# Where VectorE takes the low half of chunk 5's gated values: behind the scan item and the row piece, or ahead of both

## The chip, the cores and the metric

The kernel runs on one core of a Trainium2 chip. The metric is the device time of one launch in microseconds (us); smaller is better. Every time below that is read from a trace is from one profiled execution.

## The reference, cut to what matters

The program is one block of a network. A layer norm feeds two branches, and their outputs are added to the input: a selective state-space scan, and a mixture of 8 experts of which each token uses 2.

```python
xn = _layernorm(x)                                   # x: 4 x 1024 x 512
# scan branch (shortened): u from a convolution, delta and B, C from u
deltaA = jnp.exp(jnp.einsum('bld,dn->lbdn', delta, A))      # n = 16 states
def step(h, inp):
    dA, dBu, c = inp
    h = dA * h + dBu
    return (h, jnp.einsum('bdn,bn->bd', h, c))
y = ys.transpose(1, 0, 2) + u * D
out = y * jax.nn.silu(r)                             # then out @ W_out + xs
# expert branch: tokens sorted by expert, hidden width 1792
h = jax.lax.ragged_dot(x_rep_sort, w1, group_sizes)
h = jax.nn.silu(h) * jax.lax.ragged_dot(x_rep_sort, w3, group_sizes)
out_sort = jax.lax.ragged_dot(h, w2, group_sizes)
```

## The kernel before

The first part (layer norm, routing, convolution and projections) runs to about 770 us, the last (output projection and the sum of the experts' outputs) from about 3070 us. Between them stands `experts_and_scan`, which the change touches. It runs the experts' matrix products and the scan side by side, in steps.

A **step** takes one tile of 256 token slots through one half of an expert: 896 of the 1792 hidden columns, as 7 chunks of 128 (f = 0 to 6). For every chunk TensorE does `up(k, f)` (24 matmuls into the PSUM tile `ph`: the w1 and w3 products) and later `down(k, f)` (6 matmuls into `po`: the w2 product). Each float32 product is made of three, from a high and a low half of either factor, so the halves have to be made first: ScalarE writes the high half with a copy (`w_hi`, `x_hi`, `h_hi`), VectorE the low half with a subtraction (`w_lo`, `x_lo`, `h_lo`).

The nonlinearity of a chunk goes through two engines: ScalarE's `tanh` (L1139), VectorE's `gate` (L1253) and `value` (L1258), ScalarE's `hidden_hi` (L1144, `h_hi`), VectorE's `hidden_lo` (L1263, `h_lo`). `down(k, f)` waits for `h_lo` of its chunk. The order on TensorE is written out by hand as the list `ORDER`; its end is up 6, down 3, down 4, down 5, next up 0, down 6, next up 1, next up 2, where "next" is the following step. Next up 0 waits for the following tile's `x_lo` (`turned`, L1247, two instructions of one half each; up 0 starts with the first half), which waits for ScalarE's `x_hi` (L1133).

Beside this, VectorE carries the scan. In each of the 64 scan steps it does 8 **scan items** (`scan_one`): two products with B (L1277), four scans (L1281), two products with C (L1284), about 2.3 us each, dealt out behind the chunks by `STEPS`: two behind chunk 0, one behind each other chunk. It also gates a **row piece** of an earlier row of the scan (`gate_piece`, L1291), which GpSimd loads by two transfers at L1016 and L1017 and stores at L1027. Six further steps at the end are **plain**: they have no scan item and no row piece.

The weights of an expert half are split once and kept for all its tiles. VectorE's part is `split` (L1237, `w_lo`), 7 per half: the first three stand in chunks 4 to 6 of the step ahead, the other four in chunks 0 to 3 of the half's own first step, which is called the **fresh step** here. In the text, the step ahead of a fresh one is the **step ahead**; a fresh step and its step ahead are a **pair**.

All engines' queues are in order. On VectorE, chunk 5 of a scan step stood so: gate 5, low half 4, value 5, the split (in the step ahead only), the scan item, the row piece; then, with chunk 6, low half 5, `turned`, gate 6, value 6, low half 6.

Of the kernel before, what the change touches and what calls it, by code (L numbers as in the profile page):

```python
# [45 lines left out]
NF = MH // P // 2  # L46
# [723 lines left out]
def experts_and_scan(nc, t, d):  # L770
# [24 lines left out]
    with ExitStack() as ctx:  # L795
# [63 lines left out]
        def meta(eng, what, k, most):  # L859
            return eng.value_load(t.meta[0:1, what, ds(k + 1, 1)], min_val=0, max_val=most)  # L860
# [361 lines left out]
        def _(eng):  # L1222
# [12 lines left out]
            def split(k, f):  # L1235
                eng.wait_ge(whi_done, k * NF + f + 1 + 1)
                eng.tensor_tensor(wlo[f][:, :], raw[f % WR][:, :], whi[f][:, :].bitcast(F32), ALU.subtract).then_inc(w_ready, 1)  # L1237

            def kept(k, f, count):

                eng.wait_ge(w_ready, k * NF + f + 1)
                eng.sem_inc(w_ready, count)

            def turned(k):
                for i in range(2):
                    eng.wait_ge(xhi_ready, k * 2 + i + 1)
                    eng.tensor_tensor(xlo[:, 2 * i:2 * i + 2, :].rearrange("p c n -> p (c n)"), px[i][:, :],  # L1247
                                      xhi[:, 2 * i:2 * i + 2, :].rearrange("p c n -> p (c n)").bitcast(F32),
                                      ALU.subtract).then_inc(xT_ready, 1)

            def gate(k, f):
                eng.wait_ge(tanh_done, k * NF + f + 1)
                eng.scalar_tensor_tensor(out=hid[RING3[f]][:, :], in0=hid[RING3[f]][:, :], scalar=1.0,  # L1253
                                         in1=ph[RING4[f]][:, 0:SLOTS], op0=ALU.add, op1=ALU.mult).then_inc(gate_step, 1)

            def value(k, f):
                eng.wait_ge(gate_step, k * NF + f + 1)
                eng.scalar_tensor_tensor(out=hid[RING3[f]][:, :], in0=hid[RING3[f]][:, :], scalar=0.5,  # L1258
                                         in1=ph[RING4[f]][:, SLOTS:2 * SLOTS], op0=ALU.mult, op1=ALU.mult).then_inc(val_done, 1)

            def hidden_lo(k, f):
                eng.wait_ge(hhi_done, k * NF + f + 1)
                eng.tensor_tensor(hlo[RING4[f]][:, :], hid[RING3[f]][:, :], hhi[RING4[f]][:, :].bitcast(F32),  # L1263
                                  ALU.subtract).then_inc(hid_done, 1)

            def scan_one(scan, n):
                row, r, j = scan
                kind, i, c = SCAN[n]
                m = row * GROUP + j
                at = m * NS + NS  # L1270
                need = lambda *key: eng.wait_ge(scan_step, at + done[key])
                if kind == "p":
                    if i == 0:
                        eng.wait_ge(row_in, row * 32 + 32)
                    eng.wait_ge(bc_in[i], m * 16 + 16)
                    eng.wait_ge(h_free[i], m + 1)
                    ins = eng.tensor_tensor(hs[i][:, :, :], du[:, :, :], bcast(bc[i][:, 0:1, :], [P, 2, SEQ]), ALU.mult)  # L1277
                elif kind == "s":
                    need("p", i, 0)
                    eng.wait_ge(dA_ready, m * 4 + i * 2 + c + 1)  # L1280
                    ins = eng.tensor_tensor_scan(hs[i][:, c, :], dA[i][:, c, :], hs[i][:, c, :], 0.0, ALU.mult, ALU.add)  # L1281
                else:
                    need("s", i, 1)
                    ins = eng.tensor_tensor(hs[i][:, :, :], hs[i][:, :, :], bcast(bc[i][:, 1:2, :], [P, 2, SEQ]), ALU.mult)  # L1284
                ins.then_inc(scan_step, 1)

            def gate_piece(k):

                eng.wait_ge(y_in, k * 32 + 32)
                flat = lambda v: v[:, :, :].rearrange("p c n -> p (c n)")  # L1290
                eng.scalar_tensor_tensor(out=flat(y_piece), in0=flat(y_piece), scalar=0.5, in1=flat(sr_piece),  # L1291
                                         op0=ALU.mult, op1=ALU.mult).then_inc(y_final, 1)
# [8 lines left out]
            def body(k, scan):  # L1301
                def chunks(fs, fresh):
                    for f in fs:
                        if f == NF - 1:
                            hidden_lo(k, f - 1)
                            turned(k + 1)
                        gate(k, f)
                        if 0 < f < NF - 1:
                            hidden_lo(k, f - 1)
                        value(k, f)  # L1310
                        if f == NF - 1:
                            hidden_lo(k, f)
                        if fresh:
                            if f + AHEAD < NF:
                                split(k, f + AHEAD)
                            else:
                                split(k + 1, f + AHEAD - NF)
                        if scan is not None:
                            for n in range(sum(STEPS[:f]), sum(STEPS[:f + 1])):
                                scan_one(scan, n)  # L1320
                            if f == NF - 2:
                                gate_piece(k)

                def work(fresh):
                    if not fresh:
                        kept(k, AHEAD, NF - AHEAD)
                    chunks(range(NF - AHEAD), fresh)
                    then = meta(eng, 1, k + 1, 2)
                    with eng.If(then > 0):
                        chunks(range(NF - AHEAD, NF), True)  # L1330
                    with eng.Else():
                        kept(k + 1, 0, AHEAD)
                        chunks(range(NF - AHEAD, NF), False)

                fresh = meta(eng, 5, k, 2)
                with eng.If(fresh > 0):
                    work(True)
                with eng.Else():
                    work(False)
# [215 lines left out]
```

## Time and profile before

| what | us |
|---|---|
| median of 3 runs | 3225.59 (3221.18 to 3225.8) |
| the profiled execution: its own time | 3224.85 |
| the profiled execution: its span, first to last instruction | 3223.4 |
| TensorE matmul (PE) busy | 2984.4, 93% of the span |
| VectorE (DVE) busy | 2333.2, 72% |
| ScalarE (ACT) busy | 1111.6, 34% |
| GpSimd (POOL) busy | 792.3, 25% |

The trace calls TensorE's matmuls PE and its weight loads PEld. In a row of the timeline stand the start in us, the duration in us, the engine, the line of the program, the operation, the tile written and the tiles read, shape and count; in square brackets the idle time of the engine ahead of it and what ended that. Consecutive instructions overlap: the distance from start to start, and not the duration, is what an instruction costs its engine. A row of windows has the stretch, its length, the busy time of PE, PEld, DVE, ACT and POOL with counts, the granted share of TensorE's clock (1.00 is 2.4 GHz, 0.50 is 1.2 GHz), the share of the DMA engines and GB/s.

### The profile page before, as it was taken

The numbers are of one execution on the slowest core, as the hardware profiler recorded it, in microseconds if no ns is written. First come the engines' busy times: TensorE is split into PE (matmuls) and PEld (weight loads), VectorE is DVE, ScalarE is ACT, GpSimd is POOL, SyncE is SP. The second block draws the span as 40 slices with busy tenths as digits, with TensorE's granted clock in tenths as the row PEclk, the third lists the DMA queues.
The fourth block names the chain that finished last, engine by engine and source line by source line (L and its number), as shares of the span: only waits on it lengthen the run. The fifth ranks groups of instructions, "written<-read, shape, count | busy, mean of one in ns | idle before, by whom it ended". The sixth has DMA issues, their size and how long they took to land. (4 is left out here: it accounts for less than half of the span.)

```text
span 3223.4 us, 61672 instructions
## 1 busy us (share of the span) xinstructions
PE 2984.4 (93%) x18320; PEld 2566.9 (80%) x18321; DVE 2333.2 (72%) x3059; ACT 1111.6 (34%) x1914; POOL 792.3 (25%) x827
## 2 busy tenths in 40 slices
PE   4789999993999999999999999999999999999889
PEld 2367768662998988888988889898989898889845
DVE  3324543526898989899898998989898989954234
ACT  1212231313343434344344343434343434433200
POOL 0007100000323232322332323232323232321144
PEclk8899999996999999999999999999999999999989
DMA  6522323215687968978889796979787987862199
GB/s 242 203 85 80 117 74 115 91 59 189 177 241 197 247 181 235 244 201 239 216 221 247 197 239 178 265 179 243 205 239 179 240 248 198 234 191 85 33 318 320
DMA packets 305246, 619.96 MB, mean 192 GB/s; under 512 B 27540, under 2 KB 175508, under 8 KB 269240
## 3 DMA queue, kind: packets, MB, share of 16 engines
q0 software_dynamic: 63088, 260.20, 35.6%
q1 hardware_dynamic: 229064, 334.16, 30.9%
q10 hardware_dynamic: 13056, 25.17, 2.0%
q8 instruction: 14, 0.23, 0.0%
q14 instruction: 24, 0.20, 0.0%
HBM read 364.54 MB, written 254.89 MB: 192 GB/s over the span
## 5 line engine op out<-in xcount | busy, mean ns | idle before, releaser
L1078 PE MATMUL ph<-x_hi,w_hi 128*128 128x256 f32 x3944 | 1125.8, 285 | 11.0 <-DVE w_lo L1237 5.4
L1078 PE MATMUL ph<-x_lo,w_hi 128*128 128x256 f32 x3944 | 1118.2, 284 | 0.0
L1078 PE MATMUL ph<-x_hi,w_lo 128*128 128x256 f32 x3944 | 1118.0, 283 | 0.0
L1078 PEld LDWEIGHTS ph<-x_hi,w_hi 128*128 128x128 f32 x3944 | 758.3, 192 | 33.0 <-issue 8.4
L1078 PEld LDWEIGHTS ph<-x_lo,w_hi 128*128 128x128 f32 x3944 | 758.4, 192 | 10.3
L1078 PEld LDWEIGHTS ph<-x_hi,w_lo 128*128 128x128 f32 x3944 | 758.0, 192 | 0.0
L1281 DVE TENSOR_TENSOR_SCAN h_states<-dA,h_states 128x1024 f32<-128x1024 f32 x256 | 585.5, 2287 | 8.3
L1092 PE MATMUL po<-w_hi,h_hi 128*128 128x512 f32 x980 | 393.6, 402 | 79.2 <-DVE h_lo L1263 79.1
L1144 ACT ACTIVATE h_hi<-hidden 128x256 fp32r<-128x256 f32 x490 | 203.4, 415 | 716.5 <-DVE hidden L1258 711.4
L1092 PE MATMUL po<-w_lo,h_hi 128*128 128x512 f32 x980 | 388.0, 396 | 0.0
L1092 PE MATMUL po<-w_hi,h_lo 128*128 128x512 f32 x980 | 384.3, 392 | 0.0
L1253 DVE SCALAR_TENSOR_TENSOR hidden<-hidden,ph 128x256 f32<-128x256 f32 x490 | 201.0, 410 | 171.2 <-ACT hidden L1139 168.7
L1139 ACT ACTIVATE hidden<-ph 128x256 f32<-128x256 f32 x491 | 185.9, 379 | 399.5 <-PE ph L1078 355.7
L1277 DVE TENSOR_TENSOR h_states<-du_b,bc 128x2048 f32<-128x2048 f32 x128 | 292.9, 2288 | 28.5 <-POOLq L1000 26.3
L1155 ACT ACTIVATE dA<-delta_b,A 128x1024 f32<-128x1024 f32 x256 | 286.5, 1143 | 74.7 <-issue 72.1
L1284 DVE TENSOR_TENSOR h_states<-h_states,bc 128x2048 f32<-128x2048 f32 x128 | 292.7, 2287 | 0.0
L1092 PEld LDWEIGHTS po<-w_hi,h_hi 128*128 128x128 f32 x980 | 185.9, 190 | 127.0 <-DVE h_lo L1263 95.8
L962 POOL DMA_INDIRECT xg<-xn_d,ids_now x144 | 246.9, 1715 | 82.7 <-POOL ids_now L958 60.7
L1263 DVE TENSOR_TENSOR h_lo<-hidden,h_hi 128x256 fp32r<-128x256 f32 x490 | 206.0, 420 | 36.3 <-ACT h_hi L1144 36.3
L958 POOL COPY ids_now<-ids 128x2 uint32 x72 | 62.7, 870 | 674.3 <-issue 435.3
L1237 DVE TENSOR_TENSOR w_lo<-w_raw,w_hi 128x1536 fp32r<-128x1536 f32 x112 | 196.6, 1757 | 31.5 <-ACT w_hi L1121 31.3
L1092 PEld LDWEIGHTS po<-w_hi,h_lo 128*128 128x128 f32 x980 | 185.4, 189 | 41.9
(193 smaller groups left out, 3686.8 us busy)
## 6 DMA issues: line engine op xcount, KB each, us to landing
bc<-bc_d SPq DMA_DIRECT2D x130, 1024.0 KB, 6.6
ud_d<-h_states POOLq DMA_DIRECT2D x128, 1024.0 KB, 10.3
w_raw<-in_w SPq DMA_DIRECT2D x336, 256.0 KB, 7.6
ys_d<-og POOLq DMA_DIRECT2D x70, 512.0 KB, 6.4
xin<-in_x SPq DMA_DIRECT2D x8, 1024.0 KB, 9.3
xn_d<-xno ACTq DMA_DIRECT2D x8, 1024.0 KB, 9.9
xnT_d<-xnT ACTq DMA_DIRECT2D x8, 1024.0 KB, 8.4
xn_b<-xnT_d SPq DMA_DIRECT2D x4, 2048.0 KB, 9.2
```

The costliest lines, as they stand in the source:

```text
L962: eng.indirect_dma_start(out=xg[:, s, :], out_offset=None, in_=d["xn"], in_offset=bass.IndirectOffsetOnAxis(ap=idc[:, s:s + 1], axis=0)).t ...
L1078: last = eng.matmul(ph[RING4[f]][:, n * SLOTS:(n + 1) * SLOTS], w[f][:, at:at + P], x[:, c, :], start=(n == 0 and c == 0 and p == 0), stop ...
L1092: last = eng.matmul(po[s][:, :], h[RING4[f]][:, s * P:(s + 1) * P], w[f][:, 2 * DM:3 * DM], start=(f == 0 and p == 0), stop=(f == NF - 1 a ...
L1139: eng.activation(hid[RING3[f]][:, :], ph[RING4[f]][:, 0:SLOTS], ACT.Tanh, scale=0.5).then_inc(tanh_done, 1)
L1144: eng.activation(hhi[RING4[f]][:, :], hid[RING3[f]][:, :], ACT.Copy).then_inc(hhi_done, 1)
L1155: eng.activation(dA[i][:, c, :], delta[:, c, :], ACT.Exp, scale=t.A[:, ds((r * 2 + c) * NST + j * 2 + i, 1)]).then_inc(dA_ready, 1)
L1237: eng.tensor_tensor(wlo[f][:, :], raw[f % WR][:, :], whi[f][:, :].bitcast(F32), ALU.subtract).then_inc(w_ready, 1)
L1253: eng.scalar_tensor_tensor(out=hid[RING3[f]][:, :], in0=hid[RING3[f]][:, :], scalar=1.0, in1=ph[RING4[f]][:, 0:SLOTS], op0=ALU.add, op1=AL ...
L1263: eng.tensor_tensor(hlo[RING4[f]][:, :], hid[RING3[f]][:, :], hhi[RING4[f]][:, :].bitcast(F32), ALU.subtract).then_inc(hid_done, 1)
L1277: ins = eng.tensor_tensor(hs[i][:, :, :], du[:, :, :], bcast(bc[i][:, 0:1, :], [P, 2, SEQ]), ALU.mult)
L1281: ins = eng.tensor_tensor_scan(hs[i][:, c, :], dA[i][:, c, :], hs[i][:, c, :], 0.0, ALU.mult, ALU.add)
L1284: ins = eng.tensor_tensor(hs[i][:, :, :], hs[i][:, :, :], bcast(bc[i][:, 1:2, :], [P, 2, SEQ]), ALU.mult)
```

## The change

Two lines of VectorE's program change places. In chunk 5 of a scan step the row piece's gate and low half 5 now stand right behind value 5; the split (where there is one) and the scan item follow, and then `turned`. In a plain step, low half 5 stands right behind value 5 without a row piece between. The instructions are the same ones, in the same number, and no other engine's program changes.

```diff
                     for f in fs:
                         if f == NF - 1:
-                            hidden_lo(k, f - 1)
                             turned(k + 1)
                         gate(k, f)
                         if 0 < f < NF - 1:
                             hidden_lo(k, f - 1)
                         value(k, f)
-                        if f == NF - 1:
+                        if f == NF - 2 and scan is not None:
+                            gate_piece(k)
+                        if f >= NF - 2:
                             hidden_lo(k, f)
...
                         if scan is not None:
                             for n in range(sum(STEPS[:f]), sum(STEPS[:f + 1])):
                                 scan_one(scan, n)
-                            if f == NF - 2:
-                                gate_piece(k)
```

On VectorE, in chunk 5 of the step ahead (`w_lo1` is the split for the fresh step's chunk 1, `hidden2` and `h_lo1` are chunk 5's gated values and their low half; ISA and REGISTER_ALU rows set up a wait or an address):

```order
 L1258 SCALAR_TENSOR_TENSOR hidden2<-hidden2,ph1 128x256
-L1236 REGISTER_ALU
-L1237 TENSOR_TENSOR w_lo1<-w_raw1,w_hi1 128x1536
-L1280 REGISTER_ALU
-L1281 SCALAR_TENSOR_TENSOR h_states1<-dA1,h_states1 128x1024
 L1289 ISA
 L1291 SCALAR_TENSOR_TENSOR y_piece<-y_piece,sr_now 128x256
 L1263 TENSOR_TENSOR h_lo1<-hidden2,h_hi1 128x256
+L1236 REGISTER_ALU
+L1237 TENSOR_TENSOR w_lo1<-w_raw1,w_hi1 128x1536
+L1280 REGISTER_ALU
+L1281 SCALAR_TENSOR_TENSOR h_states1<-dA1,h_states1 128x1024
```

The split and the scan item have moved from ahead of the row piece and the low half to behind both.

On VectorE, in chunk 5 of a step that has no split there (a fresh step's tail is one of these), to the start of `turned`:

```order
 L1263 TENSOR_TENSOR h_lo0<-hidden1,h_hi0 128x256
 L1258 SCALAR_TENSOR_TENSOR hidden2<-hidden2,ph1 128x256
-L1280 REGISTER_ALU
-L1281 SCALAR_TENSOR_TENSOR h_states1<-dA1,h_states1 128x1024
 L1289 ISA
 L1291 SCALAR_TENSOR_TENSOR y_piece<-y_piece,sr_now 128x256
 L1263 TENSOR_TENSOR h_lo1<-hidden2,h_hi1 128x256
+L1280 REGISTER_ALU
+L1281 SCALAR_TENSOR_TENSOR h_states1<-dA1,h_states1 128x1024
 L1246 ISA
 L1247 TENSOR_TENSOR x_lo<-px0,x_hi 128x512
```

The scan item, which stood between value 5 and the row piece, now stands between low half 5 and the next tile's `x_lo`.

## Rows read from the trace of the kernel before

**Rows 1.** TensorE's waits over the whole span: total us, times, longest us

```profile
PE po L1092 <- DVE h_lo L1263: 79.1, 45, 3.1
```

**Rows 2.** Windows, transpose to transpose: a kept step, a step ahead's, a fresh step's tail

```profile
1452.24:1482.90 30.66, 30.66 (x220) 28.85 (x219) 25.92 (x33) 11.13 (x21) 9.08 (x8) 1.00 0.80 211
1482.90:1516.38 33.48, 31.51 (x220) 28.76 (x219) 31.99 (x34) 18.73 (x27) 7.29 (x10) 1.00 1.00 295
1516.38:1551.02 34.64, 31.52 (x220) 28.61 (x219) 33.92 (x40) 13.85 (x26) 9.67 (x11) 1.00 0.75 181
```

**Rows 3.** Timeline of a fresh step's tail, all engines

```profile
1527.63 0.41 DVE L1258 SCALAR_TENSOR_TENSOR hidden<-hidden,ph 128x256 f32<-128x256 f32 x1
...
1527.96 2.28 DVE L1281 TENSOR_TENSOR_SCAN h_states<-dA,h_states 128x1024 f32<-128x1024 f32 x1
1528.08 0.42 ACT L1144 ACTIVATE h_hi<-hidden 128x256 fp32r<-128x256 f32 x1 [2.49 <-DVE hidden L1258]
...
1529.03 0.39 PE L1092 MATMUL po<-w_hi,h_lo 128*128 128x512 f32 x1
...
1530.16 0.40 DVE L1291 SCALAR_TENSOR_TENSOR y_piece<-y_piece,sr_now 128x256 f32<-128x256 f32 x1
1530.48 0.42 DVE L1263 TENSOR_TENSOR h_lo<-hidden,h_hi 128x256 fp32r<-128x256 f32 x1
1530.82 1.28 DVE L1247 TENSOR_TENSOR x_lo<-px,x_hi 128x512 fp32r<-128x512 f32 x2
...
1530.95 0.50 PE L1092 MATMUL po<-w_hi,h_hi 128*128 128x512 f32 x1 [1.53 <-DVE h_lo L1263]
...
1532.46 0.28 PE L1078 MATMUL ph<-x_hi,w_hi 128*128 128x256 f32 x1
...
1533.37 0.43 DVE L1263 TENSOR_TENSOR h_lo<-hidden,h_hi 128x256 fp32r<-128x256 f32 x1 [0.48 <-ACT h_hi L1144]
```

**Rows 4.** Timeline of a kept step's tail: VectorE's x_lo, TensorE's next up 0

```profile
1559.90 0.69 DVE L1247 TENSOR_TENSOR x_lo<-px,x_hi 128x512 fp32r<-128x512 f32 x1 [0.59 <-ACT x_hi L1133]
...
1563.12 0.28 PE L1078 MATMUL ph<-x_hi,w_hi 128*128 128x256 f32 x1
```

**Rows 5.** Timeline of TensorE in a fresh step: the first matmuls behind a wait

```profile
1511.99 0.39 PE L1078 MATMUL ph<-x_hi,w_hi 128*128 128x256 f32 x1 [0.27 <-DVE w_lo L1237]
1512.22 0.28 PE L1078 MATMUL ph<-x_lo,w_hi 128*128 128x256 f32 x1
1512.34 0.28 PE L1078 MATMUL ph<-x_hi,w_lo 128*128 128x256 f32 x1
```

**Rows 6.** Timeline of a step ahead: chunk 1's split, and down 5

```profile
1490.84 1.75 DVE L1237 TENSOR_TENSOR w_lo<-w_raw,w_hi 128x1536 fp32r<-128x1536 f32 x1
...
1495.51 0.50 PE L1092 MATMUL po<-w_hi,h_hi 128*128 128x512 f32 x1 [1.70 <-DVE h_lo L1263]
```

**Rows 7.** Timeline of another step ahead, where the split waits for ScalarE

```profile
1099.28 0.42 DVE L1258 SCALAR_TENSOR_TENSOR hidden<-hidden,ph 128x256 f32<-128x256 f32 x1
...
1100.40 0.40 ACT L1144 ACTIVATE h_hi<-hidden 128x256 fp32r<-128x256 f32 x1
...
1100.53 1.76 DVE L1237 TENSOR_TENSOR w_lo<-w_raw,w_hi 128x1536 fp32r<-128x1536 f32 x1 [0.83 <-ACT w_hi L1121]
```

**Rows 8.** A pair with a fall of TensorE's clock: the window, then chunk 3's split

```profile
945.00:948.00 3.00, 3.00 (x9) 2.44 (x9) 2.48 (x6) 0.42 (x1) 0.00 (x0) 0.50 1.00 278
...
951.17 1.48 ACT L1121 ACTIVATE w_hi<-w_raw 128x1536 fp32r<-128x1536 f32 x1
...
952.69 1.76 DVE L1237 TENSOR_TENSOR w_lo<-w_raw,w_hi 128x1536 fp32r<-128x1536 f32 x1 [0.49 <-ACT w_hi L1121]
```

**Rows 9.** The row piece: its second load's issue, and landings of its store (L1027)

```profile
1483.32 0.71 POOL L1017 DMA_DIRECT2D sr_now<-sr_d  x1
...
DMA to landing us min/median/max: 2.2/4.0/6.1
```

**Rows 10.** TensorE in the plain steps, 2860 to 3060 us, grouped by line

```profile
L1092 PE MATMUL po<-w_hi,h_hi 128*128 128x512 f32 x86 | 33.9, 394 | 0.0
```

## The prediction

> **What bounds the kernel now.** I read the list of waits first, since the change alters only when low half 5 is ready, and that can reach the time only through TensorE's wait for it. TensorE waits 79.1 us for low halves in all, 45 times, at most 3.1 us at once [rows 1]. That is the most the change could give; the question is how much of it is behind low half 5 and nothing else.
>
> The windows from one transpose of tokens to the next say where the waits are. In a step that keeps its weights and is followed by another such step, TensorE is busy for all of its 30.66 us and VectorE for 25.92 [rows 2]: TensorE bounds it and never waits. 35 of the 64 scan steps have no split at all. In the window that holds a step ahead's tail VectorE is busy for 31.99 of 33.48 us, in the one that holds the fresh step's tail for 33.92 of 34.64 [rows 2]: there VectorE bounds the pair, and TensorE waits for what VectorE makes. So I need the chain through VectorE in pairs, of which the scan steps have 14, and one fresh step more at the start, without a step ahead.
>
> The timeline of a fresh step's tail shows the end of that chain. Value 5 starts at 1527.63, the scan item at 1527.96, the row piece at 1530.16, low half 5 at 1530.48 and the next tile's x_lo at 1530.82 [rows 3]. TensorE's last matmul of down 4 starts at 1529.03; down 5 waits 1.53 us and starts at 1530.95, next up 0 at 1532.46 [rows 3]. Low half 4 is waited for as well (the rest of the 45 waits), and the change leaves it where it is.
>
> **The change, part by part.** *Low half 5 goes ahead of the scan item.* ScalarE's h_hi of chunk 5 runs from 1528.08 to 1528.50 in any case, as value 5 is not moved [rows 3]. Low half 5 can follow at about 1528.53 (0.03 for the hand-over, an estimate; from low half 5's end, 1530.90, to TensorE's start, 1530.95, it is 0.05 [rows 3]), end near 1528.95, and be there before down 4 is through at about 1529.27 (1529.03 and a spacing of 0.23). So down 5 follows down 4 without a wait: 1.53 us are gone at that place, in all pairs.
>
> *What is late next.* Next up 0 needs x_lo, and that still stands behind the scan item. Were VectorE no later than before, the first half of x_lo would run from 1530.82 for 0.69 us [rows 3, 4] to 1531.51, and TensorE could start at 1531.56 instead of 1532.46: 0.90 us. Down 5 is done at 1530.66, so TensorE waits anew, and a start behind a wait costs it 0.11 us: the second matmul comes 0.23 us behind the first, the third 0.12 behind the second [rows 5]. Left: 0.79 us.
>
> *What VectorE pays.* Before, the scan item covered the time that ScalarE takes for h_hi. Now only the row piece does, which takes 0.32 from start to start (1530.16 to 1530.48). Started at 1527.96, it would let go at 1528.28, and low half 5 starts at 1528.53: 0.25 us of new idle time, after which the scan item, x_lo and all behind them come 0.25 later. The other end: low half 6, which follows its value with nothing between, waits 0.48 [rows 3]; less 0.32 that is 0.16. I take 0.25, from this place itself. Queued behind that wait are, in the step ahead, chunk 1's split, the scan item and x_lo.
>
> *In a fresh step* the two make 0.79 - 0.25 = 0.54 us. That stays: the kept steps behind it have no wait on TensorE, and VectorE has some 4 us to spare in each [rows 2].
>
> *In a step ahead* low half 5 stood behind a split and the scan item, and TensorE waited 1.70 us for it in the case shown [rows 6], 1.17 to 3.08 in the 14. That TensorE gains there is worth nothing by itself, for in the fresh step that follows it waits for VectorE again (0.27 for chunk 4's split [rows 5]). What counts of a step ahead is only by how much VectorE comes out of it later:
> - In 6 of the 14 pairs neither the split in chunk 5 nor the one in the fresh step's chunk 0 waits (as at 1490.84 [rows 6]). VectorE is 0.25 later, and 0.25 more in the fresh step: 0.79 - 0.50 = 0.29 a pair, 1.7 us.
> - In 4 pairs the split of chunk 5 waits 0.76 to 0.87 us for ScalarE's w_hi, and h_hi of chunk 5 stands behind that on ScalarE: 1100.40 to 1100.80 [rows 7]. Low half 5 would now start at 1100.83 and the split at 1101.16, where before it started at 1100.53 and had the row piece and low half 5 (0.65) behind the scan item. x_lo: 1101.16 against 1100.53 + 0.65 = 1101.18, so no change. 0.54 a pair, 2.2 us.
> - In 4 pairs TensorE's clock stood at 0.50, which is 1.2 GHz, as down 5 ended its wait, next up 0 ran late, and with it tanh 0 and w_hi, for which chunk 3's split waited 0.46 to 0.49 us [rows 8]. With next up 0 some half a microsecond earlier w_hi comes sooner, VectorE arrives 0.25 later, and the wait is gone: 0.49 - 0.25 = 0.24 gained there. 0.79 + 0.24 - 0.25 = 0.78 a pair, 3.1 us.
>
> With the one fresh step at the start (0.54) that is 0.5 + 1.7 + 2.2 + 3.1 = 7.5 us.
>
> *Kept steps:* nothing. VectorE waits 0.59 us for x_hi ahead of x_lo there, which covers the 0.25, and TensorE's next up 0 comes at 1563.12, 2.5 us after the first half of x_lo is done [rows 4]. *Plain steps:* nothing; TensorE has no wait for a low half there [rows 10].
>
> *The row piece* is gated earlier, by 2.2 us, or 3.9 in a step ahead. Its second load is issued at 1483.32 [rows 9], and the gate would stand at 1490.84 [rows 6], 7.5 us on. The landing of the loads has no row. The nearest is the store of the same 128 KB, 2.2 to 6.1 us from its issue [rows 9]; so I take no wait, and keep its price as a rival. GpSimd's store waits for a gate that comes earlier, and its bc and weight loads follow VectorE's steps by 0.25 to 0.9 us at the most; nothing waited for them in a fresh step.
>
> **The sum.** The profiled execution took 3224.85 us, the median is 3225.59, so the profile is no outlier. 3225.6 - 7.5 = **3218.1 us**, or 0.23% less. A measurement of this kernel can tell about 0.2% from no change, 6.5 us, so the line between faster and same is at 3219.1.
>
> **The rivals.**
> - *VectorE pays in full everywhere.* If the waits for w_hi do not swallow the 0.25, every pair gives 0.29: 0.5 + 14 x 0.29 = 4.6 us, 3221.0. For it: 6 of 14 pairs are so already. Against it: the rows of the other 8.
> - *It pays less.* With 0.16 for 0.25 and no charge for the new start, the four kinds give 0.74, 0.58, 0.74 and 1.07: 0.7 + 3.5 + 3.0 + 4.3 = 11.5, 3214.1. Against it: the three rows of the start behind a wait.
> - *The clock falls in more pairs.* TensorE's idle time in a step ahead moves from in front of down 5 to in front of next up 0 and hardly shrinks. A fall made VectorE wait some 0.49 us [rows 8]; in the 10 pairs without one that is 4.9 us, so 3223.0. The Trainium skill, TensorE: Matmul & The Clock Gate, Part 1, says that the throttled state is the default and that activity releases it, which would make any longer idle stretch a risk. The trace agrees in part: the clock fell behind a wait of 3.08 us, but in other pairs not behind 2.8.
> - *The whole gap closes.* The Trainium skill, Perfetto Trace Analysis, Optimization Strategy, advises to find the gaps of the busiest engine, to see what they wait for and to make that start sooner. As a mechanism of this kernel: if next up 0 could follow down 5 at once, the 1.53 us would come back in all 15 fresh steps, 23 us, 3202.6. Against it stands x_lo behind the scan item [rows 3].
> - *Slower: the row piece is not there yet.* In a step ahead the load shares the DMA engines with the weights, at a share of 1.00 [rows 2]. If it took 9 us, the gate would hold up VectorE's queue, low half, split and scan item, by 1.5 us in each of the 14 pairs: 7.5 - 21 = -13.5, so 3239. It turns slower than before from about 0.55 us of such a wait in each pair. Against it: 6.1 us at most for the store.
>
> **How the numbers follow.** Forecast 57% (3215.5 to 3220), VectorE in full 22%, clock 8%, pays less 6%, row piece 4%, whole gap 3%. Faster by over 0.2% are about five sixths of the forecast, the third small case and the whole gap: 48 + 6 + 3 = 57%. Same: 9 + 22 + 8 = 39%. Slower: 4%. The range leaves out the whole gap, the row piece and the far end of the others: 3213 to 3223.
>
> **What would show it.** In the trace after: down 5 starts within 0.3 us of down 4's end in all pairs; a new wait of TensorE for x_lo (L1247) of some 1.1 us in a fresh step's tail stands in its place; low half 5 waits for h_hi some 0.2 us; the row piece waits for nothing in pairs; windows of kept steps stay at 30.66, the fresh step's tail falls from 34.64 to about 34.1 to 34.4. Wrong if next up 0 starts less than 0.3 us earlier against the low half 4 ahead of it, if VectorE idles more than 0.3 us at low half 5, or if the clock falls in more than 6 of the pairs.

## The result, and the profile after

The kernel after takes **3193.86 us** (median of 4 runs, 3190.39 to 3198.23) against 3224.97 of the kernel before in the same comparison: ratio 0.9906, interval 0.9889 to 0.9924, or 31 us less. The prediction had the sign right, with 7.5 us of gain; the time lies far below its range. The profiled execution took 3190.39 us, its span is 3188.9.

Waits over the whole span, first of the kernel after, then of the kernel before (who waited, for whom: total us, times, longest us):

```profile
PE po L1092 <- DVE h_lo L1263: 30.0, 28, 1.5
PE ph L1078 <- DVE x_lo L1247: 17.5, 15, 1.2
DVE w_lo L1237 <- ACT w_hi L1121: 8.9, 7, 6.6
DVE h_states L1277 <- POOLq L1000: 3.4, 7, 0.7
ACT w_hi L1121 <- DMA w_raw<-in_w: 10.2, 8, 6.0
```

```profile
DVE w_lo L1237 <- ACT w_hi L1121: 31.3, 28, 5.5
DVE h_states L1277 <- POOLq L1000: 26.3, 40, 3.0
ACT w_hi L1121 <- DMA w_raw<-in_w: 52.4, 30, 4.9
```

TensorE's waits for low halves fell from 79.1 us [rows 1] to 30.0, and the foreseen new wait for x_lo is there, 1.17 us in each of 15 fresh steps. Not foreseen are the other three: VectorE hardly waits for ScalarE's `w_hi` any more, ScalarE hardly for the weights' transfers, and the scan's first item (L1277) hardly for GpSimd.

The windows of the kernel after that answer to [rows 2], transpose to transpose (a kept step, a step ahead's, a fresh step's tail):

```profile
1440.12:1470.80 30.68, 30.68 (x220) 28.88 (x219) 26.84 (x34) 12.36 (x23) 8.41 (x9) 1.00 0.80 210
1470.80:1502.41 31.61, 31.18 (x220) 28.83 (x219) 30.78 (x34) 17.53 (x26) 10.72 (x9) 1.00 1.00 287
1502.41:1536.67 34.26, 31.52 (x220) 28.63 (x219) 33.43 (x39) 13.80 (x26) 8.82 (x10) 1.00 0.75 186
```

A kept step is as long as before. The fresh tail is 0.38 us shorter here, 0.28 in the mean of 15. The step ahead is 1.87 us shorter here; over all 14 the mean went from 34.25 to 31.99 us, which is 31.6 us in sum and nearly the whole gain. In none of the pairs does the clock fall any more (4 before).

The fresh step's tail after, which answers to [rows 3]:

```profile
1513.63 0.41 DVE L1258 SCALAR_TENSOR_TENSOR hidden<-hidden,ph 128x256 f32<-128x256 f32 x1
...
1513.96 0.41 DVE L1291 SCALAR_TENSOR_TENSOR y_piece<-y_piece,sr_now 128x256 f32<-128x256 f32 x1
1514.08 0.42 ACT L1144 ACTIVATE h_hi<-hidden 128x256 fp32r<-128x256 f32 x1 [2.49 <-DVE hidden L1258]
...
1514.53 0.43 DVE L1263 TENSOR_TENSOR h_lo<-hidden,h_hi 128x256 fp32r<-128x256 f32 x1
1514.87 2.28 DVE L1281 TENSOR_TENSOR_SCAN h_states<-dA,h_states 128x1024 f32<-128x1024 f32 x1
...
1516.41 0.39 PE L1092 MATMUL po<-w_hi,h_lo 128*128 128x512 f32 x1
1517.07 1.26 DVE L1247 TENSOR_TENSOR x_lo<-px,x_hi 128x512 fp32r<-128x512 f32 x2
1517.96 0.38 PE L1078 MATMUL ph<-x_hi,w_hi 128*128 128x256 f32 x1 [1.16 <-DVE x_lo L1247]
```

This tail is as the prediction drew it: low half 5 stands 0.90 us behind value 5, down 5 runs through without a wait (its last matmul at 1516.41), and next up 0 waits 1.16 us for x_lo behind the scan item.

**Where the rest comes from: GpSimd's queue in the kept steps.** First the kernel before in a kept step's tail, then the kernel after, at the same place in the step; GpSimd (POOL) is issuing the second gather of the next tile's tokens (L962), and behind it the first add into the row store (L994):

```profile
1457.60 2.28 DVE L1281 TENSOR_TENSOR_SCAN h_states<-dA,h_states 128x1024 f32<-128x1024 f32 x1
...
1457.92 2.76 POOL L962 DMA_INDIRECT xg<-xn_d,ids_now  x1 [0.31 <-issue]
...
1460.67 1.04 POOL L994 DMA_DIRECT2D ud_d<-h_states  x1
```

```profile
1445.54 1.20 POOL L962 DMA_INDIRECT xg<-xn_d,ids_now  x1 [0.30 <-issue]
...
1446.38 2.29 DVE L1281 TENSOR_TENSOR_SCAN h_states<-dA,h_states 128x1024 f32<-128x1024 f32 x1
1446.73 1.05 POOL L994 DMA_DIRECT2D ud_d<-h_states  x1
```

Before, VectorE's scan item of chunk 5 started just ahead of the gather's issue, and the issue took 2.76 us and ended 0.80 us behind the scan item. After, the row piece and low half 5 stand ahead of the scan item, the issue is nearly through when that starts, and takes 1.20. In the kernel before, between 800 and 2860 us, 54 issues of gathers took about 1.03 us and 74 took over 1.15, up to 4.87; every one of the 74 ends 0.8 to 0.9 us behind the end of a scan item (49) or of a split (25) of VectorE. The lines' own rows, before and after (min/median/max in ns):

```profile
L962 POOL DMA_INDIRECT xg<-xn_d,ids_now x144: 944/1311/4872, 762.9 to 3034.1; - x144
```

```profile
L962 POOL DMA_INDIRECT xg<-xn_d,ids_now x144: 949/1029/2478, 763.2 to 2997.9; - x144
```

The Trainium skill states the rule on its page SBUF — State Buffer, section SBUF: two separate sides: VectorE and GpSimd share one pair of ports, held as an exclusive lock for a whole instruction, and a VectorE operation with two SBUF inputs holds it against a GpSimd operation that reads SBUF. The rows agree: scan item and split have two such inputs, and the gather reads its row numbers from `ids_now` in SBUF. The add, which reads no numbers, is not held: at 1446.73 its issue of 1.05 us lies inside the scan item.

GpSimd's queue is serial, so a gather that is through sooner moves all that follows. Mean start in a kept window, in us after its transpose: first add 8.44 before, 6.73 after; second add 18.74 before, 16.91 after. The step ahead follows a kept step, and its weight loads (SPq) begin some 13 us ahead of its transpose. The kernel before and the kernel after there: GpSimd's second add (1 MB) and output store (L976, 512 KB), the second w2 piece that the SP queue issues, then the `w_hi` and `w_lo` of the split in chunk 4:

```profile
1471.07 0.96 POOL L994 DMA_DIRECT2D ud_d<-h_states  x1
...
1473.13 5.88 SPq L888 DMA_DIRECT2D w_raw<-in_w  x1
...
1479.33 0.73 POOL L976 DMA_DIRECT2D ys_d<-og  x1 [7.30 <-issue]
...
1484.47 1.49 ACT L1121 ACTIVATE w_hi<-w_raw 128x1536 fp32r<-128x1536 f32 x1 [0.72 <-DMA w_raw<-in_w]
1485.99 1.76 DVE L1237 TENSOR_TENSOR w_lo<-w_raw,w_hi 128x1536 fp32r<-128x1536 f32 x1 [0.81 <-ACT w_hi L1121]
```

```profile
1456.32 0.96 POOL L994 DMA_DIRECT2D ud_d<-h_states  x1
...
1462.81 2.11 SPq L888 DMA_DIRECT2D w_raw<-in_w  x1
...
1464.75 0.73 POOL L976 DMA_DIRECT2D ys_d<-og  x1 [7.47 <-issue]
...
1469.85 1.48 ACT L1121 ACTIVATE w_hi<-w_raw 128x1536 fp32r<-128x1536 f32 x1
1471.76 1.75 DVE L1237 TENSOR_TENSOR w_lo<-w_raw,w_hi 128x1536 fp32r<-128x1536 f32 x1
```

Against the step's transpose (1482.90 and 1470.80) the add moved from -11.8 to -14.5 us, the split from +3.1 to +1.0; the 5.88 us in which the SP queue stood on one issue are 2.1, and ScalarE and VectorE wait for nothing. The means of the 14 pairs say the same. The weight loads begin at the same place in both kernels, 12.9 us ahead of the transpose in the mean, but the weights for the split in chunk 4 are complete 1.77 us behind the transpose before and 1.11 us ahead of it after. The add itself took 10.6 us from issue to landing before, and 8.4 after. From the rows that is the theory, called *queue* below: **the scan item's place frees GpSimd's gather, GpSimd's transfers move out of the weight loads, and the split waits of the steps ahead go.** Its rival, *direct*: TensorE or VectorE gain from the early low half itself. The experiments are to tell which.

### The profile page after: what moved, and what is told of

It is laid out like the page before. It is cut to its first block and busy times, and to the rows that moved or that the text cites. A ratio compares the mean times of both kernels' runs of the same rounds, so it can differ in the third digit from the quotient of the medians.

```text
span 3188.9 us, 61672 instructions
## 1 busy us (share of the span) xinstructions
PE 2976.8 (93%) x18320; PEld 2562.7 (80%) x18321; DVE 2334.0 (73%) x3059; ACT 1112.4 (35%) x1914; POOL 758.3 (24%) x827
## 5 line engine op out<-in xcount | busy, mean ns | idle before, releaser
L1253 DVE SCALAR_TENSOR_TENSOR hidden<-hidden,ph 128x256 f32<-128x256 f32 x490 | 200.2, 408 | 177.2 <-ACT hidden L1139 177.2
L1277 DVE TENSOR_TENSOR h_states<-du_b,bc 128x2048 f32<-128x2048 f32 x128 | 292.4, 2284 | 5.0 <-POOLq L1000 3.4
L958 POOL COPY ids_now<-ids 128x2 uint32 x72 | 101.5, 1410 | 760.4 <-issue 435.0
L435 PE MATMUL front<-xn_hi,conv_hi 128*128 128x512 f32 x512 | 203.9, 398 | 8.3 <-DVE xn_lo L559 8.3
L1258 DVE SCALAR_TENSOR_TENSOR hidden<-hidden,ph 128x256 f32<-128x256 f32 x490 | 203.5, 415 | 4.8
```

The lines of the kernel that those rows point to most:

```text
L435: last = eng.matmul(o[:, :], w[:, k, c, m * P:(m + 1) * P], x[:, c, h * HALF + k:h * HALF + k + HALF], start=(k == 0 and c == 0 and p == 0 ...
```

## The experiments

Medians in us; ratio to the kernel before in the same comparison, with its interval; VectorE's waits for `w_hi` per step ahead, and the mean start of the second add of the last kept step, in us ahead of the step ahead's transpose.

| kernel | median | ratio | waits for w_hi | second add |
|---|---|---|---|---|
| before | 3221.1 to 3225.0 | 1 | 1.70 | 12.2 |
| after | 3193.86 | 0.9906 (0.9889, 0.9924) | 0.04 | 14.3 |
| kept_only | 3193.28 | 0.9905 (0.9888, 0.9921) | 0.45 | 14.2 |
| pairs_only | 3216.70 | 0.9980 (0.9971, 0.9990) | 1.22 | 12.4 |
| kept_lo5_late | 3201.29 | 0.9936 (0.9916, 0.9956) | 0.92 | 13.9 |
| after_held | 3255.58 | 1.0099 (1.0082, 1.0116) | 1.11 | 10.8 |
| kept_held | 3226.59 | 1.0016 (1.0002, 1.0030) | 2.25 | 13.4 |
| before_add_first | 3286.42 | 1.0194 (1.0177, 1.0211) | 6.40 | 15.9 |
| kept_add_first | 3221.53 | 1.0000 (0.9990, 1.0010) | 1.36 | 12.1 |
| last_kept_add_first | 3228.47 | 1.0025 (1.0015, 1.0034) | 2.78 | 15.6 |
| ys_behind | 3234.31 | 1.0036 (1.0022, 1.0050) | 0.58 | 11.6 |
| add_first_ys_behind | 3226.10 | 1.0019 (1.0006, 1.0032) | 0.67 | 15.1 |
| kept_fresh | 3195.67 | 0.9921 (0.9905, 0.9938) | 0.84 | 13.9 |
| fresh_x_lo_first | 3180.78 | 0.9878 (0.9850, 0.9907) | 1.23 | 13.5 |
| fresh_tail_first | 3175.09 | 0.9857 (0.9837, 0.9878) | 0.70 | 13.9 |
| fresh_tail_add_first | 3207.31 | 0.9957 (0.9942, 0.9971) | 2.84 | 15.7 |
| fresh_tail_ys_behind | 3229.76 | 1.0024 (1.0014, 1.0033) | 0.26 | 12.8 |

**Which steps carry the gain: `kept_only` and `pairs_only`.** The new order as a choice, `new`, true in kept tails alone, or in the tails of steps ahead and fresh steps alone:

```diff
                         if f == NF - 1:
-                            hidden_lo(k, f - 1)
+                            if not new:
+                                hidden_lo(k, f - 1)
                             turned(k + 1)
...
                         value(k, f)
+                        if f == NF - 2 and new:
+                            gate_piece(k)
+                            hidden_lo(k, f)
...
-                            if f == NF - 2:
+                            if f == NF - 2 and not new:
                                 gate_piece(k)
```

> The new order stands in the kept steps alone (no split in the step); steps ahead and fresh steps keep the old one. Theory P (GpSimd): in a kept step VectorE's scan item of chunk 5 stood on top of GpSimd's second gather, which took some 2.8 us to issue instead of 1.0 to 1.2, and with it GpSimd's following 1 MB transfer into ud_d came 1.8 us later; moved, everything that GpSimd sends is earlier, the DMA engines are free sooner for the weights of the step ahead, and VectorE's waits for w_hi there (some 22 us in all) go. P expects 20 to 28 us less than before, 3197 to 3205. Theory D (direct): TensorE's wait for low half 5 in pairs is what was worth the time; TensorE never waits in a kept step, so D expects 3225, no change.

> The complement: the new order in steps ahead and fresh steps alone, the old one in kept steps. P expects the blind forecast's sum for the pairs, 5 to 10 us less than before, 3215 to 3220, with VectorE's waits for w_hi in chunk 4 of the step ahead still there. D expects all of the 31 us, 3194.

The kept steps, in which TensorE waits for nothing in either kernel, give all of the gain, 31.2 us, more than *queue* had expected (28 at most); the pairs, which the prediction was about, give 7.75 us. VectorE's waits in the profile of kept_only, then of pairs_only:

```profile
DVE w_lo L1237 <- ACT w_hi L1121: 14.9, 14, 6.6
DVE h_states L1277 <- POOLq L1000: 0.2, 1, 0.2
```

```profile
DVE w_lo L1237 <- ACT w_hi L1121: 24.9, 21, 5.7
DVE h_states L1277 <- POOLq L1000: 19.2, 29, 3.1
```

So the step ahead gains from what is done in the steps ahead of it. The two parts don't add up in the medians: 31.2 and 7.75 apart, 31.1 together. The profiled spans (3193.0 of kept_only, 3188.9 of after) do differ by 4.1, not far from the fresh tails' 0.38 x 15 = 5.7; intervals of 11 us can't decide that.

**The scan item's place, or the early low half: `kept_lo5_late`.** kept_only, where the low half in the new place goes into a spare buffer that nobody reads:

```diff
+            def spare_lo(k, f):
+                eng.wait_ge(hhi_done, k * NF + f + 1)
+                eng.tensor_tensor(spare[:, :], hid[RING3[f]][:, :], hhi[RING4[f]][:, :].bitcast(F32), ALU.subtract)
...
-                            if not new:
-                                hidden_lo(k, f - 1)
+                            hidden_lo(k, f - 1)
...
                             gate_piece(k)
-                            hidden_lo(k, f)
+                            spare_lo(k, f)
```

> New order in kept steps alone (3193.3), but the low half 5 that TensorE gets is back in its old place behind the scan item; in its new place stands one more low half 5 that goes into a spare buffer and that nobody reads (0.33 us more of VectorE in each kept step). So the scan item starts as late as in the changed kernel, and TensorE gets low half 5 as late as before or later. If the place of the scan item against GpSimd's gather makes the gain: 3191 to 3199, second gathers of kept steps about 1.2 us. If an early low half 5 makes it: 3219 to 3228.

TensorE gets low half 5 later than before, and 20.6 of the 31 us are there, a little short of what *queue* expected (2.3 us over its upper end). So the early low half is not the cause. The row piece has moved, too, but nobody waits for it: GpSimd's store of it starts at least 3.6 us behind its gate in every step of the kernel before, held in 58 of 64 by the first add's landing:

```profile
POOL yg_d L1027 <- DMA ud_d<-h_states: 557.0, 58, 12.8
```

The scan item's place is left as the cause. The second gathers of kept windows take 1.2 us in the mean, 2.7 before. The gain is 10.6 us smaller than that of kept_only. In the profiles most of the difference stands in the steps ahead (32.38 us for 31.96), where the weights of chunk 4's split come late in 6 of the 14 (0.5 to 2.1 us behind the transpose); why they do so there no run tells.

**GpSimd's queue later, VectorE's order new: `after_held` and `kept_held`.** after_held is the kernel after, kept_held is kept_only; the first add waits for chunk 5's scan item, in kept_held only in some steps:

```diff
-                eng.wait_ge(scan_step, m * NS + NS + done["q", i, 0])
+                eng.wait_ge(scan_step, m * NS + NS + (done["s", 1, 1] if i == 0 else done["q", i, 0]))
```

```diff
+                with eng.If(next_fresh + later_fresh < 1):
+                    eng.wait_ge(scan_step, k * NS + NS + done["s", 1, 1])
+                    eng.sem_inc(pool_sync, 1)
                 add_y(row, k, 0)
```

> The changed kernel, with one wait of GpSimd moved: its first transfer into ud_d of a step waits until VectorE's scan item of chunk 5 is done (it waited for the product with C of chunk 2), so it is issued some 8.6 us after the transposes in a kept step, about as in the kernel before, without any load on the port. VectorE, ScalarE and TensorE are untouched. P expects most of the gain to be lost: 3208 to 3220. D expects 3194, as GpSimd is on nobody's path.

> The run that has the new order in kept steps alone (3193.3), with one thing more: in kept windows GpSimd's first add waits until the scan item of chunk 5 is done, which brings it back to 8.5 to 11 us after the transpose, where it stood before the change (8.4). VectorE's order is the new one. If GpSimd's early add carries the gain, the gain is lost: 3218 to 3240, and w_hi waits of 1 us or more per step ahead are back. If VectorE's order itself does, 3190 to 3198.

Both lose the whole gain though VectorE has the new order, after_held far more than was expected. The dose was too large: the held add starts 10.6 to 11.2 us after the transpose in kept windows and 15 in the pairs (before: 8.4 and 6.6). And the condition in kept_held is one step off: it holds the add in the fresh tail and the kept steps behind it, and not in the last kept step. VectorE's waits in kept_held:

```profile
DVE h_states L1282 <- POOLq L1000: 75.2, 39, 5.5
DVE w_lo L1242 <- ACT w_hi L1126: 40.0, 27, 6.5
```

So GpSimd's queue can cost 30 us and more by itself. These runs don't show that it was late by just the price of the gain.

**GpSimd's queue earlier, VectorE's order old: `before_add_first`, `kept_add_first`, `last_kept_add_first`.** In all steps, in the same steps as kept_held (the same slip), and in the one kept step ahead of a step ahead. The edits of the first and the last; kept_add_first has the last one's with the condition of kept_held:

```diff
+                add_y(row, k, 0)
                 eng.wait_ge(xg_turned, k + 2)
                 eng.sem_inc(pool_sync, 1)
                 gather(k + 2)
                 with eng.If(k > 0):
                     stored(k - 1)
-                add_y(row, k, 0)
                 added(k, 0)
```

```diff
+                with eng.If(later_fresh > 0):
+                    add_y(row, k, 0)
                 gather(k + 2)
...
-                add_y(row, k, 0)
+                with eng.If(later_fresh < 1):
+                    add_y(row, k, 0)
```

> The kernel before, with VectorE's old order, and GpSimd's first transfer into ud_d issued ahead of the step's gather instead of behind it: some 7 us earlier, however long the gather's issue takes. P expects at least the gain of the earlier transfer, 20 us or more below before, 3205 or less. D expects 3225.

> The kernel before with VectorE's order untouched; only GpSimd's queue changes, and only in steps whose next two steps load no weights at once (the kept windows): there the first add into the row store is issued ahead of the two gathers instead of behind them, so it starts about 2 us after the transpose instead of 8.4. In steps ahead and fresh steps the gathers stay first, unlike the run that moved the add everywhere. If the gain of the changed kernel is that GpSimd's adds of the kept steps come early enough to be out of the way of the weight loads of the step ahead, this gives most of it without touching VectorE: 3195 to 3208, VectorE's waits for w_hi in steps ahead fall from 1.7 us to under 0.5, the second add comes before 16.9 us after the transpose. If VectorE's own order in the kept steps makes the gain, the time stays at 3219 to 3228.

> The kernel before with VectorE's order untouched. GpSimd's first add is issued ahead of the two gathers in one step only of each group: the last kept step ahead of a step ahead. (The run kept_add_first, by a condition that is one step off, had done this in fresh steps and in the first kept steps, and not in that last one.) If what counts is when the add of the last kept step's second state comes against the weight loads of the step ahead, it now comes some 15.7 us ahead of the step ahead's transpose instead of 12.2 (14.3 in the changed kernel): VectorE's waits for w_hi fall from 1.7 us a step ahead to under 0.3, the windows of steps ahead from 34.3 to 32 to 32.5, and the time to 3192 to 3203, with VectorE's order the old one. If the gain needs VectorE's order, 3219 to 3228 and waits for w_hi over 1 us.

*Queue*, in the form that an earlier add is a better one, falls here. kept_add_first leaves the last kept step's second add where it was (12.1 us ahead), and the time, too. In before_add_first that add starts 15.9 us ahead; the step ahead's own first add now starts 2.3 us ahead of the transpose, in the midst of the weight loads, and VectorE waits 6.4 us per step ahead. In last_kept_add_first the second add is as early as was meant, and the waits are longer than before. One reason is in the landings: started 15.6 us ahead, the add takes 10.6 us and is done 5.0 us ahead of the transpose, no sooner than in the kernel after, where it starts 14.3 us ahead and is done at 5.9. GpSimd in a kept step's end there (the transpose is at 1486.09), and VectorE's waits of the whole run:

```profile
1470.27 0.97 POOL L994 DMA_DIRECT2D ud_d<-h_states  x1 [3.06 <-DVE h_states L1288]
1477.26 0.73 POOL L976 DMA_DIRECT2D ys_d<-og  x1 [6.01 <-ACT og L1166]
```

```profile
DVE w_lo L1241 <- ACT w_hi L1125: 46.5, 27, 5.4
```

The output store moved, too: 8.8 us ahead of the transpose, against 6.1 after and 3.6 before, by the rows above, so it runs ahead of the weights of chunks 1 and 2. Where that store is added to what stands there, in 7 of the 14 pairs, the windows of steps ahead are 35.6 to 38.1 us long, in the 7 others, where it only writes, 31.8 to 33.7. So the theory has to be put so: **the weights wait for all that GpSimd has queued by then, the add and the store.**

One pair of this run is the nearest to a direct test. There the last kept step's first add lands some 5 us later than in most pairs, beside loads for the next row, and so the second add starts 13.7 us ahead of the transpose (at 2359.91) and the store 5.7, much as in the kernel after, with VectorE's order the old one. The add lands after 8.5 us, VectorE's split in chunk 4 waits 0.1 us, and the window is as short as in the kernel after. (Another pair, with the add at 14.5 but the store still at 8.6, has the longest window of the run, 38.1 us.) The add, the store and the window:

```profile
2346.24 0.97 POOL L994 DMA_DIRECT2D ud_d<-h_states  x1
...
2354.20 0.73 POOL L976 DMA_DIRECT2D ys_d<-og  x1 [6.99 <-issue]
```

```profile
2359.91:2391.72 31.81, 31.47 (x219) 28.75 (x218) 31.01 (x34) 18.41 (x26) 9.76 (x8) 1.00 1.03 299
```

**That form tested: `ys_behind` and `add_first_ys_behind`.** The output store behind the loads of the row piece, in the kernel before, and in last_kept_add_first:

```diff
                 with eng.If(k > 0):
-                    outputs(k - 1)
                     added(k - 1, 1)
                 eng.dma_start(y_piece[:, :, :], before_piece("ud", row, j)).then_inc(y_in, 16)
                 eng.dma_start(sr_piece[:, :, :], before_piece("sr", row, j)).then_inc(y_in, 16)
+                with eng.If(k > 0):
+                    outputs(k - 1)
```

> The kernel before with VectorE's order and GpSimd's adds untouched; GpSimd's store of the output tile, which stood ahead of the loads of the row piece, stands behind them, so that in a step ahead it is issued about 1 us after the transpose instead of 3.6 us ahead of it, when most of the weights of chunks 3, 0, 1 and 2 have been loaded. If what GpSimd has queued during the weight loads delays them: VectorE's waits for w_hi in steps ahead fall from 1.7 us to 0.5 to 1.1, the time to 3200 to 3214. If the output store does not matter to the weights: 3219 to 3228.

> As last_kept_add_first (3228.5; VectorE's order the old one), with the output store behind the row piece's loads, too. So the add lies early (15.6 us ahead of the transpose) and the store late (about 5.5 us ahead instead of 8.8). If GpSimd's traffic during the weight loads makes the waits for w_hi: they fall from 2.8 us a step ahead to under 0.5, and the time to 3192 to 3205. If not: 3222 to 3232.

The waits for `w_hi` fall, from 1.70 to 0.58 us a step ahead as expected, and from 2.78 to 0.67 (expected: under 0.5), with VectorE's order the old one. In add_first_ys_behind the weights themselves come sooner: ScalarE's `w_hi` in chunk 4 starts 0.43 us behind the transpose, 2.15 in last_kept_add_first. So GpSimd's traffic does hold up the weights. In ys_behind it starts at 1.39 for 1.88, so part of that fall is only VectorE coming later itself. The times, which were expected to fall, rise or hardly move, for the store now delays what is behind it in the queue. VectorE's waits in ys_behind:

```profile
DVE h_states L1278 <- POOLq L1000: 70.1, 52, 9.2
DVE w_lo L1238 <- ACT w_hi L1122: 15.4, 19, 5.3
```

The first add of the step ahead starts 12.6 us after its transpose instead of 6.6, and the scan's next first item, which needs the add's buffer, waits 70.1 us in all instead of 26.3. GpSimd's queue is bounded from both sides: by VectorE's scan behind, and by the weight loads ahead. What the change does in the kept steps, taking idle time out of that queue, helps both; to move its entries about helped one and cost the other in these runs.

**Faster orders: `kept_fresh`, `fresh_x_lo_first`, `fresh_tail_first`, and two with GpSimd changed.** kept_fresh has the new order in kept and fresh tails, the old one in steps ahead. fresh_x_lo_first then brings x_lo and chunk 6 ahead of chunk 5's scan item in fresh tails. fresh_tail_first does so with all three scan items:

```diff
+                def fresh_tail():
...
+                    gate(k, 4)
+                    hidden_lo(k, 3)
+                    value(k, 4)
+                    gate_piece(k)
+                    hidden_lo(k, 4)
+                    gate(k, 5)
+                    value(k, 5)
+                    hidden_lo(k, 5)
+                    turned(k + 1)
+                    gate(k, 6)
+                    value(k, 6)
+                    hidden_lo(k, 6)
+                    items(4, 5, 6)
```

> New order in kept steps and in fresh tails, old order in steps ahead. If the fresh tails' gain (0.39 us in each of 15) and the kept steps' gain add up and the step ahead loses 0.55 us by the new order, as the windows of the runs so far say: 3185 to 3190. If the step ahead's 0.55 us comes from the fresh tail ahead of it or from GpSimd, 3192 to 3198 as in the changed kernel.

> As the run before it, and in fresh tails the next tile's x_lo, gate, value and low half of chunk 6 stand ahead of the scan item of chunk 5. TensorE's new wait for x_lo there (1.16 us in each of 15 fresh steps) goes, unless x_lo then waits for ScalarE's x_hi: x_hi is there 12.6 to 13.1 us after the transpose, x_lo would start at 12.6 instead of 14.7. If it holds, 1.1 us in 15 places less than the run before: 3168 to 3174, fresh windows 33.1. If VectorE, which is busy without a gap to the end of the next step, is only late somewhere else, 3182 to 3190, with new waits of TensorE in the kept step behind.

> As fresh_x_lo_first (3180.8), and in fresh tails the scan item of chunk 4 goes to the end too: gate, low half and value of chunks 4 to 6, row piece and x_lo in one run, the three scan items behind them. TensorE's last wait there, 1.5 us for low half 4 in each of 15 fresh steps, goes: 3158 to 3168, fresh windows 31.2 to 31.6. If three scan items in a row (6.7 us) make the next step's gate 0 or the second add late: 3172 to 3190, with new waits of TensorE in the first kept step.

> Both together: fresh_tail_first, and GpSimd's add ahead of the gathers in the last kept step. If the waits for w_hi that came back with the reordered fresh tails (1.2 us a step ahead in fresh_x_lo_first) hang on that add: 10 to 18 us below fresh_tail_first, 3142 to 3156. If they come from VectorE being late in the step ahead for another reason: within 4 us of fresh_tail_first.

> fresh_tail_first (3175.1), with the output store behind the row piece's loads. There VectorE still waits 0.72 us for w_hi in a step ahead, in 5 of 14 much more than in the rest. If the store's place does it: 3162 to 3170. If it does not: 3172 to 3178.

kept_fresh can't be told from the kernel after. The fresh tail is 34.24 us in kept_fresh, 32.74 and 33.05 in the next two (means of 15), the step ahead 32.35, 33.17 and 32.32. So fresh_x_lo_first gains more in the fresh tail than was expected (33.1) and loses part of it in the steps ahead, and fresh_tail_first comes out by the second of its two expectations. **3175.09 us is the lowest median of the study, 0.9857 of the time before (0.9837 to 0.9878);** the interval of fresh_x_lo_first overlaps it. It keeps a wait of 1.3 to 1.6 us in most of its fresh tails, now for low half 0 of the next step, whose gate stands behind three scan items in a row. The last two miss both of their expectations. GpSimd's add moved ahead in the last kept step costs 32 us there, where it cost the kernel before 7; the store moved behind costs 55, and its profile shows the exchange at its plainest, few waits for `w_hi`, many for GpSimd:

```profile
DVE h_states L1278 <- POOLq L1000: 79.5, 33, 9.6
DVE w_lo L1238 <- ACT w_hi L1122: 11.3, 13, 5.7
```

## Why the prediction was wrong, by its steps

- **"Kept steps: nothing."** This is the step that failed. It looked at TensorE and at VectorE's spare time there, and both readings hold: the windows are 30.66 us still. But the new order in kept steps alone measured 31.2 us where the term was put at nothing. The prediction did not ask whom the moved scan item had been holding up. GpSimd's row beside it, 1457.92 with 2.76 us, was in the trace of before, next to issues of 1.03 us; 74 of 128 had that sign. On GpSimd the prediction said that its store waits for the row piece's gate, where in 58 of 64 steps it waits for the first add's landing, and that nothing waited for the loads in a fresh step.
- **"VectorE's waits for w_hi" in 8 pairs.** It took them as given (0.76 to 0.87, 0.46 to 0.49) and asked where the 0.25 us would vanish. It left out the largest: the split in chunk 4 waits 0.44 to 2.39 us in all 14 pairs, 1.33 of the 1.70 us a step ahead. They were the larger cost, and they hung on when the weights came.
- **The pairs' sum.** 7.5 us forecast, 7.75 measured where the pairs alone have the new order, but that the two agree is luck. By the windows of pairs_only the fresh tails give 4.3 us where 15 x 0.54 = 8.1 were forecast, and the steps ahead 5.3 where the three kinds together made -0.5. In the fresh tail shown the gain is 0.38 us for 0.54. What VectorE pays is the 0.25 that was forecast: x_lo starts 3.44 us behind value 5, 3.18 before. The term that was mis-sized is the hand-over from x_lo to TensorE, 0.23 us in each of 15 tails for the 0.05 taken from low half 5; TensorE's new wait is 1.17 us for the 1.1 named.
- **That TensorE's gain in a step ahead is "worth nothing by itself"** does not quite hold: in pairs_only the step ahead is 33.87 us long, 34.25 before, which is the 5.3 us above (the clock falls in 2 of them for 4); how they come about no run tells. In the kernel after, the step ahead gains more, since the weights come sooner.
- **The rivals.** The clock fell in no pair for the 4 before. There it had fallen behind waits of 2.3 to 3.1 us, though not behind others of 2.3 to 2.8; after, TensorE's longest wait for a low half is 1.5 us. The row piece waited once, 0.4 us, in a kept step. The whole gap did not close: 1.16 us of it stands in front of next up 0, behind the scan item, as the prediction said.

What stays open: no run made just the 1.7 us of the kept steps' gathers earlier in all steps with VectorE's order the old one. So the last link, from the freed gather to the weights, rests on the rows, on kept_only and kept_lo5_late, on add_first_ys_behind for the traffic, and on the one pair of last_kept_add_first; the size of each share is not measured. Nor does any run tell why an add begun earlier takes longer to land.

## What to carry to other kernels

When an instruction moves on one engine, look in the trace at every other engine during its old and its new time, GpSimd's issues too: an issue longer than its usual length names the instruction that held it. A step in which nothing waits can still set when a later step's transfers run; follow its queues to the next step that does wait. And in this kernel a serial queue of transfers was improved by taking idle time out of it, and not by changing the order of its entries.

## What the runs showed of the hardware

- A gather's issue by GpSimd (1.03 us when free) that meets a scan item or a split of VectorE ends 0.8 to 0.9 us behind that operation, up to 4.9 us long. The Trainium skill, SBUF — State Buffer, section SBUF: two separate sides, says who blocks whom, and that agrees; its section A bandwidth-pool intuition that's wrong (but worth ruling out) has a transfer that GpSimd issues beside a VectorE copy blocked until some 115 ns behind VectorE's end. For the gather's issue the rows show 0.8 to 0.9 us, most of the 1.03 that a free one takes. The issue of a plain add is 881 to 1074 ns in all 128 cases of the kernel before, beside scan items or not.
- The SP queue stood 5.88 us on the issue of one piece of weights while GpSimd's 1 MB add was under way, and 2.1 us with the add begun 2.7 us sooner against the loads; the longest issue of a step ahead's weights is 4.1 us in the mean of 14 before, and 2.2 after.
- The last kept step's second add, 1 MB added to the row store, took 8.6 us from issue to landing in the mean of the 99 cases of all kernels in which it started 13.5 to 14.75 us ahead of the step ahead's transpose, 10.6 in the 84 with under 13, and 10.8 in the 45 with 15.5 or more.
